# Softplus of a selective scan's dt: series chosen by a minimum, and the product with u on GpSimd

## The edit

Softplus is max(z, 0) + ln(1 + e) with e = exp(-|z|). Before, where e was below 2^-7, a series took the place of the logarithm, by a mask and a predicated copy. Now both are computed and the lesser is taken; the logarithm's added constant is 1 + 2^-23. The series is a square on ScalarE, (e * sqrt(1/3) - 0.75 * sqrt(1/3))^2, and one product on VectorE, (square + 13/16) * e. The bias of dt is a 65th row of the matmul that forms z, against a row of ones in xd, and dt is written once, by a pass that takes max(z, 0) from PSUM and adds the minimum. The product dt * u moves from VectorE to GpSimd, where one product of the old series is dropped. ScalarE asks for one table set that holds both Exp and Ln, before the loop and after each Silu. The logarithm of an item is issued tile by tile and the schedule is drawn together. GpSimd adds five small passes on 128x4 that refine the reciprocal root of the RMS norm. The diff, without most of the edits to buffers, semaphores and loads:

```diff
@@ -18,7 +18,8 @@
 EPS = 1e-5
 ALPHA = 0.1
 MASKED = -1.0e30
-SMALL_E = 2.0 ** -7
+ONE_UP = 1.0 + 2.0 ** -23
+THIRD = (1.0 / 3.0) ** 0.5
 
 
 SHRINK = 2.0 ** -40
...
@@ -396,18 +395,15 @@
         SQUARE = [8, 11, 14, 17]
         SILU = 21
         XD, XD_HALVES, BCT = [23], [23, 24], [26]
-        Z = [27, 29, 31, 33]
-        SLOPE, LOGS, RMS = [31, 33, 41, 42], 36, 38
-        SMALL = [30, 32, 34, 36]
-        CUBIC = [33, 35, 43, 44]
-        SERIES = [37, 38, 45, 46]
-        REPLACE, FINISH, TIMES = [39, 40, 48, 49], [41, 42, 51, 52], [43, 44, 54, 55]
-        UT = [45, 46, 55, 56]
+        Z, LOGS = [27, 30, 33, 36], [29, 32, 35, 38]
+        LOG_RMS, RMS = 36, 38
+        SERIES, LESSER, FINISH = [30, 33, 36, 39], [31, 34, 37, 40], [32, 35, 38, 41]
+        TIMES, UT = [33, 36, 39, 42], [38, 41, 44, 47]
         TURN, MO = [46, 49, 52, 55], [50, 53, 56, 59]
         GATE = [58, 60, 61, 62]
 
         STAGES = (("turn", TURN, -1, "dve", 1), ("mo", MO, -1, "dve", 2), ("xnT", XNT, 1, "act", 1), ("in", IN, 1, "dve", 4),
-                  ("xd", XD, 1, "act", 2), ("bcT", BCT, 1, "act", 1), ("z", Z, 1, "dve", 2),
+                  ("xd", XD, 1, "act", 2), ("bcT", BCT, 1, "act", 1), ("z", Z, 1, "dve", 5),
                   ("uT", UT, 1, "act", 1), ("gate", GATE, 0, "act", 1))
         bg_at, drained_by = {}, {"act": [], "dve": []}
         bg_jobs = []
...
@@ -542,6 +538,8 @@
                 sp.dma_start(xin[:, u, :, :], x[u].rearrange("(t p) d -> p t d", p=P)).then_inc(x_loaded[u], 16)
             for dst, src in loads[0::2]:
                 sp.dma_start(dst, src).then_inc(w_loaded, 16)
+            sp.dma_start(dt_w_sb[R:R + 1, :].rearrange("a (f p) -> a f p", p=P), dt_b.rearrange("(a p) f -> a f p", a=1),
+                         allow_slow_non_contiguous=True).then_inc(w_loaded, 16)
 
             def keep_x2(b):
                 sp.wait_ge(ln_done, b * (2 * TT) + 2 * TT)
...
@@ -681,16 +679,24 @@
                     if i - 3 >= i0:
                         pool.wait_ge(bg_full, filled("mo", i - 3, JT - 1))
                     pool.wait_ge(inverse, 2 * (i + 1))
+                    root, square = inv_rms[:, 1, :], inv_rms[:, 2, :]
+                    pool.tensor_scalar(inv_rms[:, 0, :], mean_sq[:, :], -0.5 / D, -0.5 * EPS, ALU.mult, ALU.add).then_inc(polished, 1)
+                    pool.tensor_tensor(square, root, root, ALU.mult).then_inc(polished, 1)
+                    pool.wait_ge(polished, 5 * i + 2)
+                    pool.tensor_tensor(square, square, inv_rms[:, 0, :], ALU.mult).then_inc(polished, 1)
+                    pool.wait_ge(polished, 5 * i + 3)
+                    pool.tensor_scalar(square, square, 1.5, 1.0, ALU.add, ALU.mult).then_inc(polished, 1)
+                    pool.wait_ge(polished, 5 * i + 4)
+                    pool.tensor_tensor(root, root, square, ALU.mult).then_inc(polished, 1)
+                    pool.wait_ge(polished, 5 * i + 5)
                     for j in range(JT):
                         pool.tensor_scalar(xn[:, j, :], xin[:, u, h * JT + j, :],
                                            inv_rms[:, 1, j:j + 1], 1.0, ALU.mult, ALU.mult).then_inc(normed, 1)
 
-                def soften(i, f):
-                    n = i * KI + f
-                    pool.wait_ge(soft_exp, n + 1)
-                    pool.wait_ge(slope_ready, n + 1)
-                    pool.tensor_tensor(series[:, f % 2, :], series[:, f % 2, :], soft_e[:, f, :], ALU.mult)\
-                        .then_inc(cubic_step, 1)
+                def times_u(i, f):
+                    pool.wait_ge(bg_by_dve, taken("z", i, f))
+                    pool.wait_ge(xm_ready, i * KI + f + 1)
+                    pool.tensor_tensor(dtu[:, f, :], dt[:, i % 2, f, :], xm[:, f, :], ALU.mult).then_inc(dtu_ready, 1)
 
                 def spread_b(v):
 
@@ -731,8 +737,8 @@
                         add_bias(i0 + s)
                     if p is not None and r == NORM:
                         normalise(i0 + p)
-                    if p is not None and r in CUBIC:
-                        soften(i0 + p, CUBIC.index(r))
+                    if p is not None and r in TIMES:
+                        times_u(i0 + p, TIMES.index(r))
 
                 for u in range(2):
                     b = g0 * 2 + u
...
@@ -845,13 +851,16 @@
                     u, q, m, h = item_at(i - i0)
                     if j == 0:
                         act.wait_ge(x_loaded[u], 16 * (g0 + 1))
-                        act.wait_ge(dt_ready, KI * max(i - 1, 0))
+                        if i >= 2:
+                            act.wait_ge(bg_by_dve, taken("z", i - 2, KI - 1))
                     if m == 1:
                         act.wait_ge(bg_by_dve, taken("mo", i - 4, j))
                     act.activation(unused[:, j, :], xin[:, u, h * JT + j, :], ACT.Square, accum_out=mean_sq[:, j:j + 1])\
                        .then_inc(squares, 1)
 
                 def log_rms(i):
+                    if i > 0:
+                        act.wait_ge(normed, JT * i)
                     act.wait_ge(squares, JT * (i + 1))
                     act.activation(inv_rms[:, 0, :], mean_sq[:, :], ACT.Ln, scale=1.0 / D, bias=eps_sb[:, 0:1]).then_inc(inverse, 1)
 
@@ -888,27 +897,22 @@
                         act.activation(gate[:, f, :], gate[:, f, :], ACT.Silu).then_inc(gate_ready, 1)
 
                 def decline(i, f):
-                    n = i * KI + f
+                    bank = psD[:, bg_bank("z", i, f), :]
                     act.wait_ge(bg_full, filled("z", i, f))
-                    act.activation(soft_e[:, f, :], psD[:, bg_bank("z", i, f), :], ACT.Abs, bias=dt_b_sb[:, f:f + 1])\
-                       .then_inc(soft_abs, 1)
-                    act.wait_ge(soft_abs, n + 1)
+                    act.activation(soft_e[:, f, :], bank, ACT.Abs).then_inc(soft_abs, 1)
+                    act.wait_ge(soft_abs, i * KI + f + 1)
                     act.activation(soft_e[:, f, :], soft_e[:, f, :], ACT.Exp, scale=-1.0).then_inc(soft_exp, 1)
 
-                def slope(i, f):
+                def logarithm(i, f):
                     n = i * KI + f
                     act.wait_ge(soft_exp, n + 1)
-                    if n >= 2:
-                        act.wait_ge(replaced, n - 1)
-                    act.activation(series[:, f % 2, :], soft_e[:, f, :], ACT.Copy, scale=1.0 / 3.0, bias=-0.5)\
-                       .then_inc(slope_ready, 1)
-
-                def logarithms(i):
-                    for f in range(KI):
-                        act.wait_ge(soft_exp, i * KI + f + 1)
-                        if f == 0:
-                            act.wait_ge(dt_ready, KI * i)
-                        act.activation(soft_ln[:, f, :], soft_e[:, f, :], ACT.Ln, bias=1.0).then_inc(soft_log, 1)
+                    if n >= 3:
+                        act.wait_ge(lesser, n - 2)
+                    act.activation(series[:, n % 3, :], soft_e[:, f, :], ACT.Square, scale=THIRD, bias=eps_sb[:, 2:3])\
+                       .then_inc(square_ready, 1)
+                    if i >= 1:
+                        act.wait_ge(bg_by_dve, taken("z", i - 1, f))
+                    act.activation(soft_ln[:, f, :], soft_e[:, f, :], ACT.Ln, bias=eps_sb[:, 3:4]).then_inc(soft_log, 1)
 
                 def spread_b(v, j):
 
...
+                        act.wait_ge(bg_by_dve, taken("z", i, KI - 1))
                     if c >= DA_SLOTS:
                         act.wait_ge(scanned, g0 * RUN + c - DA_SLOTS + 1)
                     act.activation(da_ring[:, c % DA_SLOTS, :], dt[:, i % 2, f, :], ACT.Exp,
                                    scale=negA[:, f, n:n + 1]).then_inc(da_ready, 1)
 
+                act.preload_act_table_set("natural_log_exp_and_others")
                 for c in range(-2 * CHUNKS, RUN + TAIL):
                     r, k, s, p, p2 = when(c)
                     if 0 <= c + DECAY_AHEAD < RUN:
@@ -958,10 +963,12 @@
                         silu_conv(i0 + p)
                     if k is not None and r == SILU:
                         silu_gate(i0 + k)
+                    if r == SILU:
+                        act.preload_act_table_set("natural_log_exp_and_others")
                     if p is not None and r - 2 in XD:
                         i = i0 + p
                         act.wait_ge(c_stored, 16 * i)
-                        bg_drain("xd", i, 0, xd[0:R + 2 * NS, :], rows=R + 2 * NS)
+                        bg_drain("xd", i, 0, xd[:, :], ACT.Identity, bias=ones_row[:, 0:1])
                     if p is not None and r - 1 in BCT:
                         i = i0 + p
                         act.wait_ge(bg_full, filled("bcT", i, 0))
@@ -969,15 +976,10 @@
                                        .rearrange("p (t c) -> p t c", t=JT), ACT.Copy).then_inc(bg_by_act, 1)
                     if p is not None and r - 1 in Z:
                         decline(i0 + p, Z.index(r - 1))
-                    if p is not None:
-                        for f in range(KI):
```

(121 more changed lines are left out.)

## What the kernel has to compute

```python
xm, res = jnp.split(xz, 2, axis=-1)
...
xm = jax.nn.silu(xc.transpose(0, 2, 1) + conv_b)
x_dbl = xm @ xp_w.T
delta = jax.nn.softplus(x_dbl[..., :DT_RANK] @ dt_w.T + dt_b)
Bm = x_dbl[..., DT_RANK:DT_RANK + D_STATE]
Cm = x_dbl[..., DT_RANK + D_STATE:]
A = -jnp.exp(A_log)

def step(h, ins):
    d_t, B_t, C_t, u_t = ins
    dA = jnp.exp(d_t[:, :, None] * A)
    h = h * dA + (d_t * u_t)[:, :, None] * B_t[:, None, :]
    y = jnp.einsum('bds,bs->bd', h, C_t)
    return (h, y)
```

## The kernel as it stood

| | before |
|---|---|
| median of 3 runs | 3,520.41 us (3,515.83 to 3,524.91) |
| profiled execution, span | 3,546.8 us |
| PE busy | 2,817.5 us (79%) |
| VectorE (DVE) busy | 2,358.7 us (67%) |
| ScalarE (ACT) busy | 1,928.5 us (54%) |
| GpSimd (POOL) busy | 1,775.1 us (50%) |

### Its profile

How to read it: one execution, slowest core, us unless ns; L and a number is a source line. 1 busy time by engine, 2 the same in 40 slices (tenths; PEclk the granted TensorE clock), 3 DMA queues, 4 the chain that set the end, 5 groups by cost and what they waited for, 6 DMA issues and landing times.

```text
span 3546.8 us, 46325 instructions
## 1 busy us (share of the span) xinstructions
PE 2817.5 (79%) x15402; PEld 2084.2 (59%) x15403; DVE 2358.7 (67%) x3266; ACT 1928.5 (54%) x3239; POOL 1775.1 (50%) x1888
## 2 busy tenths in 40 slices
PE   3888788788887995788788788887996898999910
PEld 1666566666675653666566666675656665766600
DVE  3888988988882444888988988882444332333347
ACT  4877877887781324877887887771331111111100
POOL 1777767777781001777767777781100123222261
PEclk8998999999999896998999999999995799999955
DMA  3110111111111000011111111111102023122131
GB/s 107 31 36 32 34 36 34 34 36 41 40 44 55 28 9 25 31 37 32 35 34 34 34 37 39 40 46 54 36 1 86 33 79 132 49 77 78 50 96 55
DMA packets 101822, 163.32 MB, mean 46 GB/s; under 512 B 16610, under 2 KB 55778, under 8 KB 101634
## 3 DMA queue, kind: packets, MB, share of 16 engines
q1 hardware_dynamic: 80242, 109.94, 9.8%
q0 software_dynamic: 18064, 49.21, 4.1%
q10 hardware_dynamic: 3328, 1.76, 0.2%
HBM read 127.01 MB, written 24.38 MB: 43 GB/s over the span
## 4 chain that ended last, share of the span: by engine, by line
PE 42%; DVE 23%; ACT 13%; issue 11%; DMA 9%; POOL 1%; SPq 0%; another core or an unknown queue 0%; POOLq 0%; DVEq 0%; ACTq 0%
PE psD L1083 14%; DVE arena L1614 9%; PE psD L1181 6%; PE psA L1200 5%; ACT arena L931 4%; DMA write_w_sb<-x_dram,read_w_sb 4%; DMA write_w_sb<-write_w_sb 3%; ACT arena L921 3%; PE psD L1412 3%; DMA read_w_sb<-arena 2%; PE psD L1283 2%; PE psA L1083 2%; PE psA L1258 2%; PE psA L1190 2%; PE psD L1304 2%
## 5 line engine op out<-in xcount | busy, mean ns | idle before, releaser
L720 POOL TENSOR_TENSOR arena<-arena 128x512 f32<-128x512 f32 x1024 | 1154.2, 1154 | 17.8 <-DVE arena L1614 7.4
L1181 PE MATMUL psD<-ident,arena 128*128 128x128 f32 x4096 | 686.7, 293 | 344.4 <-DVE arena L1614 318.3
L1181 PEld LDWEIGHTS psD<-ident,arena 128*128 128x128 f32 x4096 | 482.3, 148 | 605.2 <-DVE arena L1614 375.8
L931 ACT ACTIVATE arena<-arena,negA 128x512 f32<-128x512 f32 x1024 | 719.2, 711 | 26.4 <-DVE arena L1614 25.7
L1614 DVE TENSOR_TENSOR_SCAN arena<-arena,carry,psD 128x512 f32<-128x512 f32 x512 | 641.9, 1269 | 83.3 <-PE psA L1200 75.2
L1614 DVE TENSOR_TENSOR_SCAN arena<-arena,psD 128x512 f32<-128x512 f32 x512 | 612.9, 1208 | 93.4 <-PE psA L1200 75.6
L1200 PE MATMUL psA<-ident,arena 128*128 128x128 f32 x4096 | 645.1, 283 | 0.0
L921 ACT ACTIVATE arena<-arena,bc 128x512 f32<-128x512 f32 x768 | 546.0, 711 | 118.3 <-PE psD L1181 117.6
L1200 PEld LDWEIGHTS psA<-ident,arena 128*128 128x128 f32 x4096 | 510.1, 148 | 2.1 <-issue 2.1
L704 POOL TENSOR_SCALAR arena<-arena,bc 128x512 f32<-128x512 f32 x256 | 180.8, 707 | 460.7 <-PE psD L1181 390.7
L1083 PE MATMUL psD<-arena 128*128 128x512 f32 (+4 forms) x776 | 336.1, 568 | 45.9 <-POOL strip L664 31.1
(11 more groups left out here) (230 smaller groups left out, 3840.8 us busy)
## 6 DMA issues: line engine op xcount, KB each, us to landing
arena<-c_dram SPq DMA_DIRECT2D x256, 256.0 KB, 3.1
arena<-in_W POOLq DMA_DIRECT2D x16, 1024.0 KB, 7.4
write_w_sb<-write_w_sb SPq DMA_DIRECT2D x72, 128.0 KB, 2.0
ys_dram<-arena POOLq DMA_DIRECT2D x70, 128.0 KB, 2.0
arena<-in_x SPq DMA_DIRECT2D x8, 1024.0 KB, 7.2
o_dram<-arena SPq DMA_DIRECT2D x32, 128.0 KB, 1.7
arena<-o_dram SPq DMA_DIRECT2D x4, 1024.0 KB, 5.4
x_dram<-arena SPq DMA_DIRECT2D x4, 1024.0 KB, 9.5
```

The lines of the kernel that those rows point to most:

```text
L720: pool.tensor_tensor(h_ring[:, c % H_SLOTS, :], h_ring[:, c % H_SLOTS, :], c_rows[:, v % C_SLOTS, :], ALU.mult).then_inc(c_weighed, 1)
L931: act.activation(da_ring[:, c % DA_SLOTS, :], dt[:, i % 2, f, :], ACT.Exp, scale=negA[:, f, n:n + 1]).then_inc(da_ready, 1)
L1181: mm = pe.transpose(psD[:, c % FILL_BANKS, j * P:(j + 1) * P], g[:, (c // KI) % 2, j, c % KI * P:(c % KI + 1) * P], ident[:, :])
```

## Measured

The edit saved 3.8% of the run time.

| | before | after |
|---|---|---|
| median | 3,518.28 us | 3,386.91 us (3,378.92 to 3,390.38) |
| ratio, 95% interval | | 0.9624 (0.9607 to 0.9641) |
| profiled execution, span | 3,546.8 us | 3,385.0 us |
| VectorE busy | 2,358.7 us | 2,188.4 us |
| ScalarE busy | 1,928.5 us | 1,890.2 us |

What follows compares the result with a forecast made beforehand. VectorE was taken to bound the two groups of eight items, narrowly. About 2.9 us a tile, 186 us over 64 tiles, would go and about 145 us come back: 3,375 us, range 3,300 to 3,445.

Steps and rivals of the forecast that it cites:

- The main cause: Softplus passes on VectorE, taken as the bound in the two groups: six passes become three, 186 us less over 64 tiles.
- The price of a tile: VectorE's softplus passes: 5.80 us a tile before, 2.8 to 3.0 us after, so about 2.9 us go.
- The count of tiles: VectorE's saving was summed over 64 tiles: 11.6 us an item, 186 us in all.
- The share that comes back: Three quarters to four fifths of 186 us, about 145 us, as VectorE, TensorE and ScalarE alternate as bound within an item.
- ScalarE's table loads: ScalarE goes from about four table loads an item to two, 2.6 us an item at 1.283 us each.
- The feared wait of GpSimd: GpSimd waits for VectorE's last pass, holding the scan ring: 3.2 us a tile would give 3,540 us; slower 0.04.
- The five small passes: Five new tiny GpSimd passes an item on four columns, about 1.5 us an item, off the path.

## Afterwards

### Why the prediction was right, and which of its terms were off

The measured time was 3,386.91 us, where 3,375 was forecast in a range of 3,300 to 3,445. The kernel gained 131 us, mainly because VectorE has 3.06 us less to do for each tile of the softplus and the product with u; 145 us were forecast.

**The main cause held: VectorE's passes.** Beside the scans VectorE was the bound where the softplus stood: in the later stretch of an item, places 40 to 59 of its 64, it was busy for 38.0 of 39.1 us. The change took VectorE's softplus and product with u from 5.57 to 2.50 us a tile of 128x512, and that stretch went to 30.1 us, with VectorE at 28.0. That is about 9 of the 9.5 us that each item gained. In places 0 to 27, 52 of an item's 126 us, VectorE, ScalarE and TensorE were each busy for about 44.6 us, and nothing was gained there, so VectorE was the bound of a part of the item and not of all of it. Two passes a tile (the mask and the predicated copy) taken from the kernel before, with its schedule and its table loads, gave about 53 us. Four passes a tile put into the kernel after, with the new schedule and the new table loads, made it 3,635.42 us, slower than before by a ratio of 1.0333. The time follows VectorE's passes in both directions.

**The price of a tile was slightly low.** The prediction took 2.9 us a tile off; 3.06 went (356.4 - 160.3 us over 64 tiles). The old passes were read from the middle of the first group as 5.80 us and were 5.57 over the run; the new ones were priced at 2.8 to 3.0 and took 1.04, 0.80 and 0.66. The last pass, which reads PSUM, was cheaper than the bias pass that it was priced like (0.73).

**The count of tiles was too high.** The sum used 64 tiles. In each group the first item is prepared before the scans begin, and beside the last item nothing is prepared: its 95.6 and 95.5 us in the two groups became 95.5 and 94.6. So 56 tiles lie beside scans, 171 us of VectorE work, and 133.8 us were gained between scans. The preparation of the first items gave little: about 2 us before the first scan and 5.5 us between the groups.

**The share that comes back was right, 133.8 of 171 us or 78%, and its reason in part.** The prediction took three quarters to four fifths because ScalarE and TensorE would take over in turn, but no row gave that share, so the hit on it is in part luck; it also helped that the low price and the high count pull opposite ways. In places 28 to 39 ScalarE is the busiest: there four passes a tile for the softplus meet the decays and the weighing of B, and it is busy for 23.7 of 24.5 us. It was so before the change too (24.2 of 25.1), and this stretch gained only 0.6 us. VectorE stands close behind with 22.1 us, and waits 1.6 us an item for ScalarE's square. With ScalarE's square left out of the kernel after that wait fell to 0.2 us and the kernel took about 11 us less; with VectorE's minimum left out as well it took about 62 us less. So both engines hold this stretch, and how much each holds by itself is open, as the minimum alone was not left out. TensorE fills short stretches in which no softplus stands (places 60 to 63, 9.9 of 9.9 us, and 8 to 11, 10.3 of 10.3 us, both before and after); over places 28 to 39 it is busy 18.5 of 24.5 us. In places 40 to 59 it now comes close: it is busy for 27.2 of 30.1 us, where VectorE has 28.0, and VectorE's scans wait there for TensorE to free the ring of results for 1.3 us an item, 0.8 before. No run changed TensorE's work.

**ScalarE's table loads were rightly kept off the sum.** The single table set alone, put into the kernel before, gave 9 us for 30 loads of 1.283 us (38 us). The loads in the two groups fell from 74 to 44, from 4.6 to 2.8 an item, where about four and two had been counted.

**The feared wait of GpSimd did not come.** Its product with u waits for VectorE's last pass. Between 300 and 1,020 us that wait was 5.7 us over 20 products, 0.3 us a tile against the 3.2 that would have undone the gain; beside the scans of both groups it was 12.9 us over 56 products. The row is that of the product with u in GpSimd's groups of the kernel after:

```profile
L699 POOL TENSOR_TENSOR arena<-arena 128x512 f32<-128x512 f32 x20 | 27.7, 1386 | 5.7 <-DVE arena L1600 5.7
```

With the product back on VectorE the kernel took 3,416.47 us, about 31 us more than with it on GpSimd (by the ratios to the kernel before, 0.9712 and 0.9624). The five small passes took 0.2 us each, 1.0 us an item and not 1.5. VectorE's scans waited somewhat longer for TensorE to free the ring of results, 160.9 us over the run instead of 150.8.

**The part of the schedule stays open in its size.** It is not a cause by itself, as the four added passes show. But with fewer passes the arrangement seems to matter: under the old one, which leaves two tiles' passes in places 41 to 55 and issues four logarithms of ScalarE in one row, half of the removed 100 us came back with the mask and the predicated copy left out, under the new one 78% of 171. With those two left out the passes that stayed became slower, so that VectorE's busy time beside the scans fell by 85 us and not by 100, and VectorE's first pass of a tile waited for ScalarE's absolute value for 3.0 us an item instead of 1.6. The new passes in the old arrangement were not tried, so this is an inference.

### What to carry to other kernels

Price a change by places of the repeated body, not by shares of the whole: count how often the stretch that it shortens really runs beside the bound work, and read there which engine stands next and how close. Here VectorE and ScalarE stood within 1.6 us of each other in a stretch of 24.5, and taking 2.8 us an item from ScalarE alone shortened the stretch by 0.9. Work that leaves the bound engine can go to one with slack even if it must wait for the result: here the wait was 0.3 us a tile, with a ring of eight results behind that engine. No run changed the depth of the ring.

### What the runs showed of the hardware

VectorE's passes from SBUF to SBUF have no fixed price while GpSimd works. The product with u took from 0.66 to 1.69 us in the run of the kernel before, and the minimum from 0.66 to 1.44 in that of the kernel after, while the last pass, which has one PSUM input, stayed within 0.66 to 0.69. Here are the old product with u, the new minimum and the new last pass, with the shortest, median and longest duration in ns:

```profile
L1603 DVE TENSOR_TENSOR arena<-arena x64: 659/1116/1685, 74.6 to 2282.0; 128x512 f32<-128x512 f32 x64
```

```profile
L1594 DVE TENSOR_TENSOR arena<-arena x64: 657/661/1435, 67.3 to 2118.9; 128x512 f32<-128x512 f32 x64
...
L1600 DVE SCALAR_TENSOR_TENSOR arena<-psD,arena x64: 657/659/693, 68.1 to 2120.7; 128x512 f32<-128x512 f32 x64
```

In the trace of the kernel before, the old product took 0.678 us on average where GpSimd was busy for less than 30% of it (8 times) and 1.204 us where it was busy for over 90% (50 times). The mask pass, with one SBUF input, took 0.418 and 0.947 us, the bias pass from PSUM 0.733 and 0.736 us. In the trace of the kernel after the minimum shows less of it, 0.671 us (22 times) and 0.822 (29 times), and 0.957 in between (13 times). This is a coincidence in time, not an experiment on GpSimd. The Trainium skill says in "GPSIMD Engine Reference", section "1. Specifications", that GpSimd's SBUF interfaces are shared with VectorE, with contention where a VectorE instruction has two SBUF inputs or is in a 2-port perf mode. The trace agrees for the passes with two SBUF inputs; in which mode the mask pass ran it does not show.

Such changes of price shift results, too, whatever their cause. With ScalarE's square left out VectorE's minimum rose from 0.80 to 0.97 us, 10 us over the 56 tiles beside scans, in a run that was expected to give 20 us and gave 11. The four added passes were priced at 0.80 and took 0.956.
